# Attention scores of half the key pairs built from key differences on top of older scores, with wide sums on GpSimd and the value banks copied by ScalarE

**Profile.** How to read it: one execution, slowest core, us unless ns; L and a number is a source line. 1 busy time by engine, 2 the same in 40 slices (tenths; PEclk the granted TensorE clock), 3 DMA queues, 4 the chain that set the end, 5 groups by cost and what they waited for, 6 DMA issues and landing times.

```text
span 2753.1 us, 87253 instructions
## 1 busy us (share of the span) xinstructions
PE 2650.6 (96%) x36712; PEld 1124.0 (41%) x36712; DVE 1859.0 (68%) x1942; ACT 2193.4 (80%) x2216; POOL 2298.6 (83%) x2088
## 2 busy tenths in 40 slices
PE   7889999999999999999988999999999999999998
PEld 4243344444444444444433344444444444444443
DVE  5576666767676766766557666667667666666664
ACT  4467788888888888888866788888888888888887
POOL 1356999988999898999964799999999899999987
PEclk9999999999999999999999999999999999999999
DMA  6138888877878777777601687787777777777771
GB/s 205 45 78 184 165 167 168 164 160 161 168 163 166 161 163 162 163 163 161 134 8 37 141 165 162 158 169 159 163 163 161 160 163 163 161 162 163 162 157 30
DMA packets 138706, 406.85 MB, mean 148 GB/s; under 512 B 19272, under 2 KB 45384, under 8 KB 137808
## 3 DMA queue, kind: packets, MB, share of 16 engines
q0 software_dynamic: 102816, 356.56, 64.3%
q1 hardware_dynamic: 35504, 44.75, 6.0%
HBM read 16.41 MB, written 9.44 MB: 9 GB/s over the span
## 4 chain that ended last, share of the span: by engine, by line
PE 83%; DVE 8%; issue 3%; POOL 2%; ACT 2%; DMA 1%; SPq 0%; ACTq 0%; POOLq 0%; DVEq 0%
PE ps L1053 36%; PE ps L1042 32%; PE ps L1062 9%; DVE mxp L838 5%; POOL arena L493 2%; PE ps L1187 2%; DVE ot L888 2%; ACT arena L597 1%; PE ps L1102 1%; DVE pvc L875 1%; DMA accD<-arena 1%; PE ps L1215 1%; ACT ps L633 1%; PE ps L1090 1%; PE ps L1230 0%
## 5 line engine op out<-in xcount | busy, mean ns | idle before, releaser
L838 DVE TENSOR_REDUCE mxp<-ps 128x1 f32<-128x1024 f32 x1296 | 1581.6, 1224 | 742.7 <-PE ps L1062 742.6
L493 POOL TENSOR_TENSOR arena<-arena 128x512 f32<-128x512 f32 x1224 | 1746.2, 1427 | 184.2 <-ACT arena L597 99.3
L597 ACT ACTIVATE arena<-ps,bnd 128x1024 f32<-128x1024 f32 x1296 | 1373.7, 1111 | 340.2 <-PE ps L1042 317.4
L1053 PE MATMUL ps<-arena,vals 64*64 64x512 f32 x10368 | 1243.2, 591 | 6.6 <-DVE pvc L875 6.6
L1042 PE MATMUL ps<-arena 64*64 64x512 f16 x15552 | 1064.7, 376 | 10.6 <-ACT ps L633 7.3
L633 ACT ACTIVATE ps<-arena 128x1024 f32<-128x1024 f16 x612 | 628.7, 1027 | 54.2 <-ACT arena L597 1.5
L1042 PEld LDWEIGHTS ps<-arena 64*64 64x64 f16 x15552 | 456.5, 106 | 432.1 <-issue 152.3
L1062 PE MATMUL ps<-arena,QM 64*64 64x512 f16 x5184 | 514.5, 385 | 37.5 <-DVE mxp L838 32.5
L1053 PEld LDWEIGHTS ps<-arena,vals 64*64 64x64 f32 x10368 | 368.8, 133 | 408.2 <-issue 319.3
L510 POOL DMA_DIRECT2D accD<-arena x544 | 488.6, 898 | 13.2 <-DMA accD<-arena 9.9
L1062 PEld LDWEIGHTS ps<-arena,QM 64*64 64x64 f16 x5184 | 150.4, 103 | 547.1 <-DVE mxp L838 480.1
(11 more groups left out here) (127 smaller groups left out, 707.2 us busy)
## 6 DMA issues: line engine op xcount, KB each, us to landing
accD<-arena POOLq DMA_DIRECT2D x612, 512.0 KB, 4.9
accD<-accD POOLq DMA_DIRECT2D x34, 512.0 KB, 7.1
arena<-accD POOLq DMA_DIRECT2D x68, 256.0 KB, 5.2
arena<-arena SPq DMA_DIRECT2D x144, 64.0 KB, 2.5
arena<-in_x_rows SPq DMA_DIRECT2D x8, 816.0 KB, 9.8
xs<-in_x SPq DMA_DIRECT2D x4, 1152.0 KB, 16.0
f_scratch<-arena SPq DMA_DIRECT2D x32, 144.0 KB
f<-f_scratch SPq DMA_DIRECT2D x16, 288.0 KB, 10.6
```

Of the source, the lines that this page charges most:

```text
L493: nc.gpsimd.tensor_tensor(accA[:, n % 2, :], accA[:, n % 2, :], e, ALU.add).then_inc(adda_free, 1)
L597: nc.scalar.activation(E[:, :, slot_of(n % 2, p), :], ps[:, S_BANK + 2 * buf:S_BANK + 2 * buf + 2, :], ACT.Exp, scale=bnd[:, 6:7]).then_in ...
L838: nc.vector.reduce_max(flat(mxp[:])[:, v:v + 1], flat(ps[:, bank:bank + 2, :]), AX.X).then_inc(mx_free, 1)
L1053: a = nc.tensor.matmul(ps[C * t:C * t + C, ACC_BANK + r, :], V[rows, p, t, :], E[rows, t, slot_of(par, p), :], start=(p == 0), stop=(p == ...
```

**Old kernel.**

| what | value |
|---|---|
| median of 3 runs | 2752.18 us |
| the profiled execution's own time | 2755.12 us |
| its span | 2753.1 us |
| mean granted TensorE clock | 0.995 |
| busy TensorE, ScalarE, GpSimd, VectorE | 96%, 80%, 83%, 68% |
| chain of waits, TensorE's share | 83% |
| attention, 1000 to 1070 us of the span: busy TensorE, ScalarE, GpSimd, VectorE | 68.74, 57.92, 63.80, 48.85 us |
| one exponential of ScalarE (1296 of them) | 1111 ns |
| one maxima reduction of VectorE (1296) | 1224 ns |
| GpSimd's issue of one accumulating DMA (544) | 898 ns |

**Computes.**

```python
h = group_norm1(x, n1_g, n1_b)
f = dwconv(h, w3, b3) + dwconv(h, w5, b5) + dwconv(h, w7, b7)
g = jax.nn.sigmoid(conv1x1(f, gate_w, gate_b))
x = x + conv1x1(f * g, proj_w, proj_b)
h = group_norm1(x, n2_g, n2_b)
q = conv1x1(h, q_w, q_b).reshape(B, C, N).transpose(0, 2, 1)
k = conv1x1(h, k_w, k_b).reshape(B, C, N)
v = conv1x1(h, v_w, v_b).reshape(B, C, N).transpose(0, 2, 1)
attn = jax.nn.softmax(jnp.einsum('bnc,bcm->bnm', q, k) * C ** (-0.5), axis=-1)
out = jnp.einsum('bnm,bmc->bnc', attn, v)
return x + out.transpose(0, 2, 1).reshape(B, C, H, W)
```

**Patch.** Pairs 2 and 3 of every four are scored "by difference": TensorE leaves the scores of the pair two before, which uses the same banks, where they are and adds the product of the queries with the difference of the two pairs' keys, kept in a new float16 tile KD (and its low part in KL). They have no maxima term. The other pairs from 4 on are seeded, except pair 24 from the second block on. GpSimd makes the differences and low parts before the attention, and ScalarE rounds them. TensorE goes through the pairs one by one instead of two by two. GpSimd's sums take two slots at once (1024 elements); there are 10 slots instead of 12. ScalarE copies both value banks in one instruction, an accumulating DMA adds them, ScalarE adds the bias to the residual, and GpSimd makes the output. The next image's inputs are loaded in chunks.

```diff
-NSLOT = 12
+NSLOT = 10
-ROW_SUMS = 18
+RESTART = 24
-FOLD_AFTER = (5, 8, 11)
+FOLD_AFTER = (2, 4, 6)
+NORMALIZE_AFTER = 15
+DIFF = CH // 2
...
+        KD = sb("KD", [P, NCH * DIFF], F16)
...
-            return b in SEEDED and p % 2 == 1 and p >= 3
+        def by_difference(p):
+            return p % GP >= 2
+        def is_seeded(j, p):
+            return p >= GP and not by_difference(p) and not (j and p == RESTART)
...
-                nc.gpsimd.tensor_tensor(accA[:, n % 2, :], accA[:, n % 2, :], e, ALU.add).then_inc(adda_free, 1)
+                nc.gpsimd.tensor_tensor(accA[:, n % 2, :], accA[:, n % 2, :], E[:, 0, at:at + 2, :].rearrange("p s c -> p (s c)"),
+                                        ALU.add).then_inc(adda_free, 2)
...
+                elif i == 1:
+                    pool.wait_ge(folded, folds_before(d, 1))
+                    pool.wait_ge(adda_free, NSLOT + NPAIR * (n + 1))
+                    pool.dma_start(accA[:, n % 2, :], accD[:, d % 2, 0, :], accum_op=ALU.add).then_inc(folded, 16)
                 else:
+                    pool.wait_ge(folded, folds_before(d, 2))
+                    pool.dma_start(accA[:, n % 2, 0:CH], accA[:, n % 2, CH:2 * CH], accum_op=ALU.add).then_inc(folded, 16)
+            def fold_values(b, j):
+                n = blk(b, j)
+                pool.wait_ge(acc_copied, n + 1)
+                pool.dma_start(pvc[:, 0, :, :], pvc[:, 1, :, :], accum_op=ALU.add).then_inc(pv_folded, 16)
...
+            def finish(b, j):
...
                 nc.gpsimd.tensor_tensor(pvt[:], pvs, rec[:], ALU.mult).then_inc(norm_done, 1)
+                nc.gpsimd.tensor_tensor(ot[:, j % 2, :], pvt[:], xst[:, j % 2, :], ALU.add).then_inc(o_ready, 1)
...
+                def keys_and_difference(c, chunk):
...
+                    nc.gpsimd.tensor_tensor(T[:, c % 4, DIFF:CH], T[:, c % 4, DIFF:CH], T[:, c % 4, 0:DIFF], ALU.subtract
+                                            ).then_inc(diff_ready, 1)
+                    nc.gpsimd.tensor_tensor(KL[:, cols], T[:, c % 4, 0:DIFF], KH[:, cols], ALU.subtract)
+                def low_of_difference(c, chunk):
...
+                    nc.gpsimd.tensor_tensor(KL[:, cols], T[:, c % 4, DIFF:CH], KD[:, chunk * DIFF:(chunk + 1) * DIFF], ALU.subtract
+                                            ).then_inc(lo_ready, 1)
...
-                nc.scalar.activation(flat(pvc[:]), ps[:, ACC_BANK, :], ACT.Copy).then_inc(acc_copied, 1)
+                nc.scalar.activation(pvc.rearrange("p r h c -> p r (h c)"), ps[:, ACC_BANK:ACC_BANK + 2, :], ACT.Copy
+                                     ).then_inc(acc_copied, 1)
...
+            def add_bias(b, j):
...
+                nc.scalar.activation(xst[:, j % 2, :], xst[:, j % 2, :], ACT.Identity, bias=prm[:, VB:VB + 1]
+                                     ).then_inc(xst_biased, 1)
...
+                    if p == NPAIR - 1 and j + 1 < NBLK:
+                        place_maxima(n + 1)
                     exponentials(n, p)
...
-            def add_pv(n):
-                dve.wait_ge(acc_copied, n + 1)
-                nc.vector.tensor_tensor(flat(pvc[:]), ps[:, ACC_BANK + 1, :], flat(pvc[:]), ALU.add).then_inc(acc_free, 1)
...
+            def scores(b, j, p, peers):
...
+                if is_seeded(j, p):
+                    pe.wait_ge(seeded, seeds_before(b, j, p + 1))
                 keys = slice(p * P, (p + 1) * P)
+                of_hi, hi = KH, keys
+                if by_difference(p):
+                    at = p // GP * DIFF + p % 2 * P
+                    of_hi, hi = KD, slice(at, at + P)
+                terms = ((of_hi[:, hi], 0), (KL[:, keys], 0), (of_hi[:, hi], 1), (one16[:], 2))
+                opens = not by_difference(p) and not is_seeded(j, p)
+                if not opens:
                     terms = terms[:3]
...
-                for p in range(0, NPAIR, 2):
...
-                    visit(p)
-                        scores(par, p + 2, n0 + p + 1)
-                        scores(par, p + 3, n0 + p + 2, seeds_before(b, j, p + 4) if is_seeded(b, p + 3) else None)
-                    visit(p + 1)
-                    weigh(par, p, n0 + p)
-                    weigh(par, p + 1, n0 + p + 1)
+                for p in range(NPAIR):
+                    if first or p > 1:
+                        visit(p)
+                        following(p)
+                    elif p == 0:
+                        visit(0)
+                        following(0)
+                        following(1)
+                    if p == 0 and not first:
+                        visit(1)
+                        pe.wait_ge(acc_copied, n)
+                    weigh(n, p)
```

More of the change, by code:

```diff
@@ L226, in program @@
         lo_ready = sem("lo_ready")
+        diff_ready = sem("diff_ready")
+        dh_ready = sem("dh_ready")
         qs_in = [sem("qs_in0"), sem("qs_in1")]
@@ L285, in blk, with slot_of, seeds_in @@
             return NBLK * b + j
-        def slot_of(par, p):
-            return (NPAIR * par + p) % NSLOT
-        def is_seeded(b, p):
-            return b in SEEDED and p % 2 == 1 and p >= 3
-        SEEDS = sum(is_seeded(SEEDED[0], p) for p in range(NPAIR))
+        def slot_of(n, p):
+            return (NPAIR * n + p) % NSLOT
+        def by_difference(p):
+            return p % GP >= 2
+        def is_seeded(j, p):
+            return p >= GP and not by_difference(p) and not (j and p == RESTART)
+        def seeds_in(j, p):
+            return sum(is_seeded(j, q) for q in range(p))
         def seeds_before(b, j, p):
-            return SEEDS * (NBLK * SEEDED.index(b) + j) + sum(is_seeded(b, q) for q in range(p))
+            whole = b * (seeds_in(0, NPAIR) + (NBLK - 1) * seeds_in(1, NPAIR))
+            if j:
+                whole += seeds_in(0, NPAIR) + (j - 1) * seeds_in(1, NPAIR)
+            return whole + seeds_in(j, p)
         def pair0(b, j):
@@ L324, in load_x, with load_x_chunk @@
                     sp.dma_start(xs[C * h:C * h + C, :], x[b, :, h * NHALF:(h + 1) * NHALF]).then_inc(x_ready, 16)
+            def load_x_chunk(b, c):
+                for h in (0, 1):
+                    sp.dma_start(xs[C * h:C * h + C, c * CH:(c + 1) * CH], x[b, :, h * NHALF + c * CH:h * NHALF + (c + 1) * CH]
+                                 ).then_inc(x_ready, 16)
             def load_rows(b):
@@ L437, in _ @@
                 if b + 1 < B:
-                    load_x(b + 1)
+                    load_x_chunk(b + 1, 0)
                     sp.wait_ge(v_ps, NCH * (b + 1))
[L440 to L444, removed]
+                    for i in range(1, NCH - 1):
+                        attend(b, i, 0, True)
+                        load_x_chunk(b + 1, i)
+                        attend(b, i, 1, True)
+                        get_convolved(b + 1, (i - 1) // 2, ((i - 1) % 2,))
+                else:
+                    with sp.Fori(1, NCH - 1) as ii:
+                        for par in (0, 1):
+                            attend(b, ii, par, True)
                 attend(b, NCH - 1, 0, True, max_queries=False)
+                if b + 1 < B:
+                    load_x_chunk(b + 1, NCH - 1)
+                    get_convolved(b + 1, NSET - 1, (1,))
                 attend(b, NCH - 1, 1, True, queries=False, max_queries=False)
@@ L536, in total @@
                 pool.wait_ge(adda_free, NSLOT + NPAIR * (n + 1))
+                pool.wait_ge(folded, folds_before(LASTS * (b + 1), 0))
+                nc.gpsimd.tensor_tensor(accS[:], accA[:, n % 2, 0:CH], accA[:, n % 2, CH:2 * CH], ALU.add).then_inc(halves_added, 1)
+                pool.wait_ge(halves_added, b + 1)
                 pool.wait_ge(accb_out, b + 1)
-                nc.gpsimd.tensor_tensor(accS[:], accA[:, n % 2, :], accB[:], ALU.add).then_inc(sum_ready, 1)
-            def normalize(n):
+                nc.gpsimd.tensor_tensor(accS[:], accS[:], accB[:], ALU.add).then_inc(sum_ready, 1)
+            def finish(b, j):
+                n = blk(b, j)
                 pool.wait_ge(rec_ready, RECS * (n + 1))
-                pool.wait_ge(o_ready, n + 1)
                 nc.gpsimd.tensor_tensor(pvt[:], pvs, rec[:], ALU.mult).then_inc(norm_done, 1)
+                done = (b * (NBLK // 2) + j // 2) * 32
+                pool.wait_ge(norm_done, n + 1)
+                pool.wait_ge(xst_biased, dumped_block(b, j) + 1)
+                pool.wait_ge(o_stored[j % 2], done + 32)
+                nc.gpsimd.tensor_tensor(ot[:, j % 2, :], pvt[:], xst[:, j % 2, :], ALU.add).then_inc(o_ready, 1)
             def attend(b, j):
                 n = blk(b, j)
[L548 to L557, removed]
+                for g in range(NDUMP):
+                    if g == 1:
+                        first_a(n)
+                    elif g:
+                        add_a(n, g)
+                    if j < LASTS:
+                        dump(b, j, g)
+                    if j and g in FOLD_AFTER:
+                        fold_dumps(b, j - 1, FOLD_AFTER.index(g))
+                    if j and g == 3:
```

(80 more changed lines are left out.)

131 lines of the change are left out of this document (64 added, 67 removed).

**Predicted.** The prediction took TensorE to set the pace in mid-attention. From 2752 us it took 117 (products, limited by the loop) and 15 (VectorE), and added 10 (key preparation) and 20 (GpSimd, slots): 2650 us, range 2615 to 2705.

**Outcome.** Change in run time: -3.6%.

The kernel after takes 2651.89 us (median of 4 runs, 2650.96 to 2653.24) against 2752.22 us before (also a median of 4, one run more than in the table above); the ratio is 0.9636, with a 95% interval of 0.9619 to 0.9652. The profiled execution has a span of 2650.0 us.

What follows compares the result with a forecast made beforehand.

Steps and rivals of the forecast that it cites:

- The main cause: fewer products on TensorE: Mid-attention: dropping 578 groups of ones-matrix products saves at most 123 us if TensorE stays the bound; 117 us booked.
- a loop of ScalarE and TensorE of some 6.9 us; I take 1.75 us per pair: Mid-attention, four pairs with two seeds: 1.75 us per pair instead of 1.84, 117 us saved over 1296 pairs.
- VectorE loses its bank addition and output step, perhaps 15 us: VectorE's maxima loop in the attention: without these two steps, perhaps 15 us more saved.
- The split key preparation costs 10 us: Key preparation on GpSimd and ScalarE: about 5 us more per image, 10 us in the sum.
- GpSimd and the ten slots hold ScalarE up by up to 20 us: Attention: with ten slots instead of twelve, GpSimd's folds can hold up ScalarE for a further 15 to 20 us.
- the strongest way to the other side: Attention: wide sums of 3.4 us make GpSimd pace at 72 us per block, near 2820 us; chance of slower 0.07.

Runs made afterwards that it cites:

- experiment 32: The kernel after with the output step back on VectorE, without ScalarE's bias instruction and GpSimd's second sum: 2640.25 us; the 32 counts instances and is no run number.

**Why the prediction was right in its total and missed in several of its terms.**

The prediction was 2650 us and the measurement 2651.9 us. The direction and the main cause were right; the closeness of the total is partly luck, since its misses cancelled.

**The main cause: fewer products on TensorE. Right as a mechanism, mis-sized.** Scoring half the pairs as key differences leaves out 578 of 684 groups of four products with the ones matrix. At 0.213 us of streaming per group the prediction bounded this at 123 us and booked 117. With the fourth group put back in the difference pairs alone the kernel took 2732.54 us, 80.7 us more: that is how much of the gain of 100.3 us hangs on it, or a little less, as the run put back 18 groups in each of 36 blocks, 648 in all where the change left out 578. Those 648 stream for 648 x 0.213 = 138 us, and 58% of that showed in the time. TensorE was nearly the pace before (two pairs in 3.68 us, close to 17 groups of 0.213 us) and is not quite the pace after.

**The step that failed: "a loop of ScalarE and TensorE of some 6.9 us; I take 1.75 us per pair".** This was said of mid-block, four pairs of keys with two seeds (ScalarE's copies of the maxima into PSUM) among them. Four pairs measured 7.14 us, 1.785 us per pair, so mid-block the change saves 0.055 us per pair and not the 0.09 us that was booked; over 1296 pairs that is 71 us instead of 117. ScalarE's exponential, seed, exponential and seed last 4.38 us in a row; 0.15 us later come 0.64 us of scores, 0.86 of weighing and 0.21 of maxima, and 0.90 us after these the next exponential starts, 0.64 us of it scores again: 7.14 us. The instructions alone (4.27 us on ScalarE, then 0.64 + 0.86 + 0.21 + 0.64 on TensorE) come to 6.62 us and the hand-overs between the engines to 0.52 us. The prediction named 6.9 us without listing pieces; these instructions leave 0.28 us of that for the hand-overs. Without the seeds, and with the same work on TensorE, each pair came every 1.74 us, the pace of the maxima's reduction that the prediction had read as 1.72, and the kernel took 2589.06 us. So the seeds cost the kernel after 62.8 us.

**"VectorE loses its bank addition and output step, perhaps 15 us": of this size by the waits, but not shown by a run.** A block of 512 queries took 69.28 us before and 66.39 us after. Of these 2.89 us the nine groups of four pairs in a block give 9 x 0.22 = 2.0; the other 0.9 us lies where this pace is broken, as at the ends of the blocks, where these two steps stood. TensorE's waits for VectorE's maxima reduction fell from 32.5 to 15.3 us and those for the bank addition from 6.6 us to nothing. No run put the bank addition back, or the output step as slow as it was (median 1590 ns, mostly beside a sum of GpSimd).

**Where the output step went: a cost that the prediction did not have.** With the output step back on VectorE, but now mostly clear of GpSimd's sums and 475 ns long, and with ScalarE's bias instruction (492 ns per block) and the GpSimd sum that makes the output (729 ns) gone, the kernel took 2640.25 us, 11.6 us less than after. VectorE waits between two reductions anyway, 698.5 us in all, and so short a step fits there, while the bias instruction stands on ScalarE, in or near the loop that paces. That it is ScalarE's instruction and not GpSimd's that costs the time was not separated. TensorE's waits for ScalarE's seeds fell from 21.3 to 7.9 us in this run, and 83 us of further busy time on GpSimd cost nothing in another; both point to ScalarE.

**"The split key preparation costs 10 us": not seen.** This preparation stands before each image's attention. The first exponential starts at 165.9 us instead of 166.2, and the stretch between the two images is 84.1 us instead of 83.6.

**"GpSimd and the ten slots hold ScalarE up by up to 20 us", and the strongest way to the other side, a wide sum of 3.4 us: neither was seen.** A wide sum took 2.71 us, and with the sums halved again the kernel took 2652.85 us, against 2651.89. ScalarE's waits for slots that a sum or an accumulating DMA had to free came to 18.6 us (6.7 and 11.9) after and 15.4 us (4.8 and 10.6) before. The number of slots itself was not tested.

**Not in the prediction: the loads in chunks.** With the next image's inputs loaded at once, the kernel took 2665.24 us, 13.4 us more. Between 260 and 330 us GpSimd and ScalarE then waited for the accumulating DMA (7.9 and 11.4 us), and TensorE was busy for 61.7 of the 70 us. The kernel before shows the same (61.88 of 70 us), in a stretch that the prediction did not look at; there the first image's attention took 8.5 us longer than the second's.

The account: 80.7 (products) + 13.4 (loads) - 11.6 (output step against a short one) = 82.5 us of 100.3. These are prices in the kernel after, taken one at a time, and need not add up to the whole. Some 18 us are left for the rest. The steps taken off VectorE are the likeliest part of it, since TensorE's waits for VectorE fell by 17.2 + 6.6 = 23.8 us, but no run shows it.

The order pair by pair cannot be given a gain of its own in this sum. With it put back to two by two, the kernel after took 2930.83 us, 279 us more: the second seeded pair's scores wait for the second seed, and now both weighings and the next maxima product stand behind them. TensorE waited 253.9 us for seeds, against 21.3. The order is a condition of the new scores, not an extra.

**What to carry to other kernels.**

When work is taken off the busiest engine, look for the closed loops that pass through it and a second engine, add up their pieces with every hand-over between engines, and compare that with the engine's own sum: here 7.14 us for four pairs, against 32 groups of four products x 0.213 = 6.82 us of streaming on TensorE. That gap fits with the runs: 42% of the streaming time of the products put back did not show in the time. Moving a small instruction away from an engine that waits anyway, onto two others, one of which stands in the pacing loop, cost 11.6 us here even though the first engine got lighter. Look at how long such an instruction takes, too, and what it runs beside: it took 1590 ns in one place and 475 in another. And look for slow stretches of the kernel before in the rows by window: a side effect of the change on such a stretch was worth 13.4 us here, against a gain of 100.3.

**What the runs showed of the hardware.**

VectorE's output step (two tensor inputs in SBUF, 128x256) has a median of 1590 ns in the kernel before and of 475 ns in the experiment, for the same form. In the experiment 32 of its 36 instances run beside a DMA issue of GpSimd or beside nothing and take 0.47 to 0.48 us, and the 4 beside a GpSimd sum, which reads SBUF, take 2.14 to 2.56 us. Before, 30 of 36 take 1.15 to 2.23 us, each of them beside a sum. The Trainium skill, page "SBUF — State Buffer", section "Who interferes with whom", says that a VectorE instruction with two SBUF inputs contends with a GpSimd instruction that reads SBUF; these durations agree with that. At 1081.08 us of the kernel before, the VectorE instruction starts 0.04 us ahead of the sum and is still the one that is drawn out, to 1.59 us, while the sum takes 1.26 us. Where it starts 0.33 us ahead of the sum (873.61 and 873.94 us) it takes 0.48 us.

An accumulating DMA that GpSimd issues takes 1193 ns to issue on average after the change against 898 ns before, while the DMA engines' busy share mid-attention rose from 0.79 to 0.90; GpSimd's busy time for the same 544 issues grew by 160 us. The DMA engines' share is not the whole cause: with GpSimd's sums halved the issue took 1360 ns at the same share of 0.90. What draws it out was not tested. There it was part of the 83 us of further busy time that cost the kernel nothing.
